# Graph network on one core: output stores interleaved with the gathers from the start, x2 fetched one group earlier

**Profiler page.** How to read it: one execution, slowest core, us unless ns; L and a number is a source line. 1 busy time by engine, 2 the same in 40 slices (tenths; PEclk the granted TensorE clock), 3 DMA queues, 4 the chain that set the end, 5 groups by cost and what they waited for, 6 DMA issues and landing times. The chain is left out here.

```text
span 906.9 us, 8352 instructions
## 1 busy us (share of the span) xinstructions
PE 600.8 (66%) x2112; PEld 331.3 (37%) x2112; DVE 591.6 (65%) x1575; ACT 284.6 (31%) x590; POOL 582.0 (64%) x571
## 2 busy tenths in 40 slices
PE   2888873867831436899399687890472986629583
PEld 2544441534411434555166444540231432214231
DVE  4589999799995656998678887862163344522421
ACT  4575554445510112335144442542021011100110
POOL 7887860051177777777777777324777477777772
PEclk9898997878875677999689999996776988969887
DMA  9999999979988948788777777315556467755662
GB/s 283 323 349 348 345 346 396 365 259 380 366 273 242 191 131 265 210 237 235 219 230 241 203 207 207 119 69 198 162 158 177 133 219 243 235 161 172 180 186 83
DMA packets 100837, 211.88 MB, mean 234 GB/s; under 512 B 24120, under 2 KB 25909, under 8 KB 100786
## 3 DMA queue, kind: packets, MB, share of 16 engines
q0 software_dynamic: 39008, 110.48, 41.8%
q1 hardware_dynamic: 57170, 92.18, 30.7%
q10 hardware_dynamic: 4608, 8.65, 2.6%
HBM read 187.04 MB, written 31.52 MB: 241 GB/s over the span
## 5 line engine op out<-in xcount | busy, mean ns | idle before, releaser
L1050 POOL DMA_INDIRECT arena<-table,idx_all x188 | 188.4, 1002 | 57.3 <-issue 56.4
L1435 PE MATMUL bank<-arena 128*128 128x512 f32 x312 | 157.9, 665 | 90.9 <-DMA arena<-table,idx_all 55.4
L1096 POOL DMA_INDIRECT arena<-table,idx_all x156 | 157.3, 1008 | 47.6 <-issue 46.7
L1516 DVE FIND_INDEX8 arena<-ones,arena 128x8 uint32<-128x520 f32 x256 | 177.5, 694 | 0.0
L1318 PE MATMUL bank<-arena 128*128 128x512 f32 x256 | 132.6, 666 | 33.1 <-ACT arena L1139 33.1
L1435 PEld LDWEIGHTS bank<-arena 128*128 128x128 f32 x312 | 65.0, 214 | 183.8 <-issue 132.9
L1359 PE MATMUL bank<-ident,arena 128*128 128x128 f32 x752 | 97.4, 291 | 51.9 <-DVE arena L1629 51.9
L1006 POOL DMA_INDIRECT pair_adj<-in_adj_dram,pair_idx x80 | 102.1, 1276 | 25.6 <-issue 24.7
L1359 PEld LDWEIGHTS bank<-ident,arena 128*128 128x128 f32 x752 | 91.9, 152 | 71.2 <-DVE arena L1629 64.4
L1812 DVE TENSOR_TENSOR bank<-bank,x_all 128x512 f32<-128x512 f32 x32 | 22.3, 697 | 138.7 <-PE bank L1435 124.9
L1629 DVE TENSOR_TENSOR arena<-arena,bank 128x2048 f32<-128x2048 f32 (+8 forms) x32 | 105.2, 3286 | 1.1
(11 more groups left out here) (212 smaller groups left out, 804.5 us busy)
## 6 DMA issues: line engine op xcount, KB each, us to landing
arena<-in_adj_dram SPq DMA_DIRECT2D x31, 2048.0 KB, 15.0
table<-arena ACTq DMA_DIRECT2D x32, 264.0 KB
x_all<-in_x_dram SPq DMA_DIRECT2D x32, 256.0 KB, 12.0
arena<-table,idx_all POOLq DMA_INDIRECT x344, 3.8
x_dram<-x_all SPq DMA_DIRECT2D x12, 256.0 KB, 3.6
x_all<-x_dram SPq DMA_DIRECT2D x12, 256.0 KB, 3.6
arena<-in_adj_dram SPq DMA_DIRECT2D x2, 1024.0 KB, 9.3
score_dram<-zeros SPq DMA_DIRECT2D x8, 256.0 KB, 6.0
```

Of the source, the lines that this page charges most:

```text
L1050: g.indirect_dma_start(ring[:, at + k, :], None, table0, bass.IndirectOffsetOnAxis(ap=idx_all[:, s, column:column + 1], axis=0), bounds_ch ...
L1096: g.indirect_dma_start(ring[:, RING1[j] + k, 0:D], None, table1, bass.IndirectOffsetOnAxis(ap=idx_all[:, t, k:k + 1], axis=0), bounds_chec ...
L1435: last = mm(bank[j % 4][:], edge_diag[j % 2][:, k, :], ring[:, RING1[j] + k, 0:D], start=(k == 0), stop=(k == caps(t) - 1))
L1516: found_at = v.max_index(found[u][:, g, :], ones8[:], adj_sb[b][:, g, :])
```

**Timings so far.**

| what | value |
|---|---|
| time, median of 3 runs | 908.71 us (907.95 to 908.98) |
| profiled execution: time, span | 908.71 us, 906.9 us |
| GpSimd (POOL) busy | 582.0 us (64%) |
| VectorE (DVE) busy | 591.6 us (65%) |
| TensorE (PE) busy | 600.8 us (66%) |
| late gathers (L1096) | 156 of 1008 ns |
| output stores (L1102) | 32 of 1017 ns |
| late matmuls (L1435) | 312 of 665 ns |
| granted TensorE clock, mean | 0.852 |

**Task.**

```python
h = jnp.maximum(_layernorm(x), 0.0)
x = x + _L0_gnn_ref(h, adj, ...)          # graph attention, then an MLP of four layers
h = jnp.maximum(_layernorm(x), 0.0)
x = x + _L1_gnn_ref(h, adj, pairs, ...)   # the late stage
# _L1_gnn_ref:
scores = jnp.zeros((HEADS, n, n)).at[:, sub, obj].set(att)
scores = jnp.where(mask[None], -jnp.inf, scores)     # mask: no edge in adj
scores = scores.at[:, di, di].set(1e-07)
attn = jax.nn.softmax(scores, axis=2)
return (attn.sum(axis=0) / HEADS) @ inst_feature
```

**Change tried.** The stores of the output tiles are issued one after each tile's gathers from tile 3 on, the store of tile s-3 behind the gathers of tile s. Before, none was issued until tile 7, and then up to two per tile until they had caught up. Besides, SyncE fetches the x2 tiles four tiles of work further ahead relative to its score loads.

```diff
             for n in range(QUADS):
                 load_scores(n)
-                while fetched < AWAY and SEQ.index(fetched + XS) < n * QUAD - 3:
+                while fetched < AWAY and SEQ.index(fetched + XS) < n * QUAD + 1:
                     fetch_x2(fetched)
                     fetched += 1
...
-            put_out = 0
             for s in range(TILES):
                 gather_late(s)
                 if s == 2:
...
-                if s >= 7:
-                    for _ in range(2):
-                        if put_out <= s - 3:
-                            scatter_out(put_out)
-                            put_out += 1
-            for s in range(put_out, TILES):
+                if s >= 3:
+                    scatter_out(s - 3)
+            for s in range(TILES - 3, TILES):
                 scatter_out(s)
```

**Effect.** Change in run time: +0.78%.

The kernel takes 915.25 us (median of 8 runs, 913.63 to 916.74) against 908.67 us before in the same comparison: a ratio of 1.0078, 95% interval 1.0062 to 1.0093, so it is slower by 6.6 us. The profiled execution took 915.72 us, its span is 913.4 us.

What follows compares the result with a forecast made beforehand. The prediction took GpSimd's one-after-another issue of indirect transfers to pace the late stage. Standstills of 13.4 + 1.7 us less 8.4 us of removed waits gave +6.7 us, hence 915.5 us, range 912.5 to 918.5.

Steps and rivals of the forecast that it cites:

- GpSimd's queue sets the end: Late stage: GpSimd issues indirect transfers one after another, a gather 1.00 us plus 0.30 us gap, and paces the kernel.
- Standstill of 13.4 us at the first store, 1.7 at the second: GpSimd after tile 3's gathers: waits from 657.83 to about 671.5 us for output 0, then 1.7 us more for output 1.
- No third wait at tile 5: Output 5 comes near 716 us, just when GpSimd reaches its store after tile 8, so no third wait or a small one.
- The old waits of 8.4 us go: GpSimd's two long waits, for output tiles 5 and 7, vanish: 5.48 + 2.94 = 8.4 us beyond gaps gained.
- The change removes 13.80 us of VectorE's idle time and 16.16 us of TensorE's, and that buys nothing: At tile 3 VectorE's buffer wait and TensorE's wait behind it go, but they stood in the shadow of gathers issued ahead.
- The earlier fetches make VectorE wait for scores at tiles 9, 13 and 17, off the path: Earlier x2 fetches hold score loads back; VectorE waits a few us at these tiles, off the path or costing under 2 us.
- Sum +6.7, time 915.5 us: Whole kernel: 13.4 + 1.7 - 8.4 = +6.7 us, with no later GpSimd idle time absorbing it; chance of slower 0.94.
- The rival forecast: The released TensorE chain sets the end; the 8.4 us go unreplaced and the kernel takes about 900 us; chance of faster 0.04.

**Why the prediction was right.**

The main cause: GpSimd, which issues the late stage's 156 gathers and 32 stores one behind another at 1.3 us each, now comes to the first store before its output exists. It stands still for 13.60 us there and 1.88 us at the second store, 14.9 us beyond the usual gaps of 0.30, and gets back only the two waits that it had before, 5.78 us for output tile 5 and 3.24 us for tile 7, 8.4 us beyond gaps. With the change of the stores alone the kernel took 917.18 us against 909.25; with nearly the same early release of the output buffers (output 3 begins at 680.77 us, in the changed kernel at 680.64), but the first store only after the gathers of tile 5, it took 901.87.

- *GpSimd's queue sets the end.* Held. It stood still for no output between 677 us and the last store. Tile 11's first gather, from which on the queue has the same order in both kernels, moved from 727.16 to 734.48 us, and the end of the last store but one from 889.97 to 897.24 us, 7.3 us later both times. The forecast for the queue was +6.7.
- *Standstill of 13.4 us at the first store, 1.7 at the second.* Measured 13.3 and 1.6 beyond the gap of 0.30. The first is right by small errors that cancelled: output 0 was done at 670.91 us and not at 671.45, the store began not at once but 0.83 us after that, and the standstill began at 658.14 us and not at 657.83. Moving that one store alone gave 912.92 us, +3.7.
- *No third wait at tile 5.* Held, closely: the output was done at 715.04 us and GpSimd came to its store at 717.33. The rough values on the way were 1 us off (the 15 gathers were there by 698.58 us, not 699.5).
- *The old waits of 8.4 us go.* Held: both stores came with a gap of 0.30.
- *The change removes 13.80 us of VectorE's idle time and 16.16 us of TensorE's, and that buys nothing.* That it buys nothing held. VectorE's wait for a buffer went, and output 3 came 14 us earlier. TensorE's idle time did not go: it was 16.86 us, now for gathered rows in place of weights, and TensorE began tile 5 at 698.58 against 698.41 us. The prediction's own estimate of when these rows land, 699.5 us, had left no room for it to go.
- *The earlier fetches make VectorE wait for scores at tiles 9, 13 and 17, off the path.* Held in its effect, short in its list: a fourth wait came at tile 21 (1.68 us; 13.5 us in the four). With the fetches alone moved the kernel took 910.10 us, ratio 1.0005 (0.9986 to 1.0025), and the waits were 15.7 us.
- *Sum +6.7, time 915.5 us.* Measured +6.6, 915.25 us. Part of the closeness is luck. The queue lost 0.6 us more than forecast, 7.3 and not 6.7: 0.3 us ahead of the changed code, where the store of the scores now waited 0.78 us, and some tenths in records that were longer than 1.00 us (1.22 for the first store, 1.43 for the first gather of tile 5). The end gave 0.7 us back, as the wait of the last store fell from 8.24 to 7.50 us. That last piece was in no term of the sum, which had later idle time absorb nothing. It came from TensorE: the 10 matmul records of the last tile took 6.23 us at a granted clock of 0.73, and 7.17 us at 0.63 in the kernel before, behind idle times of 4.60 and 4.94 us. Whether the change has to do with that clock, no run shows; with the stores alone it was 0.68, and the last store waited 7.87 us.

The rival forecast, that the freed TensorE chain sets the end and the kernel falls to 900 us, had the right size for the old waits and the wrong engine. Nearly that time was reached (901.87 us), but by a store order in which GpSimd does not wait for outputs 0 to 4.

**What to carry to other kernels.**

When an engine with an in-order queue paces a stage, an instruction placed early in it costs the time by which it precedes its input, and it pays back only the waits of that same engine that it removes later; waits of other engines that it removes (here 13.8 us of VectorE for a buffer) count for nothing until they reach that queue. So place a store by two times read from the timeline: when its input exists, and when its buffer is first missed. Here outputs 0 to 2 were done at 671 to 681 us and the buffer was first wanted at 681; two stores behind the gathers of tile 5 (678 us) nearly hit the gap between them (VectorE waited 1.5 us for the buffer). In the kernel before, that was a change of one number in the code, and worth 7.4 us, as against the 6.6 us lost here.

**What the runs showed of the hardware.**

- Direction and place made next to no difference to the cost of this stage's indirect transfers on GpSimd: gathers mostly 1.00 us and stores 1.02 us, with gaps of 0.30, among each other or apart. The Trainium skill ("DMA: Bandwidth & Descriptors", section "SWDGE vs HWDGE vs iDMA") says that for a transfer issued from GpSimd cores there compute the descriptors in software. In this stage the 1.3 us per transfer in GpSimd's queue, and not bandwidth, set the pace: in the changed kernel GpSimd had no idle time but its gaps between 735 and 896 us, while the 16 DMA engines were 66% busy.
- From the end of VectorE's record of an output to the start of the store that waited for it 0.83 us passed in the changed kernel (670.91 to 671.74) and 0.85 at the second store (675.32 to 676.17): GpSimd's wait for VectorE costs this much beyond the work waited for.
- The store that ended a standstill of 13 to 14 us was longer than the usual 1.02 us in all three kernels that had one: 1.22, 1.23 and 1.22 us. This does not show that the standstill is the cause: single longer records stand in every trace, in the kernel before a store of 1.22 us at 833.65 us behind a plain gap, in the changed kernel a gather of 1.43 us.
- The moved standstill left TensorE's clock as it was: in both kernels the mean granted clock between 655 and 700 us was 0.69 (between its two levels of 1.2 and 2.4 GHz), and TensorE was busy for 20.0 and 19.8 of these 45 us. With the stores from tile 5 on it was busy for 34.4 us of the same stretch, at 0.83.
